# First convolution by region: three convolution stages one step apart

## What was changed

The unit of the first convolution becomes one region with all 32 image pairs (512 columns) instead of four image pairs over the whole width (448 columns). Step `s` of 51 holds the first convolution of region `s`, the depthwise convolution of region `s-1` and the pointwise one of region `s-2`; strided convolutions stand at the ends of certain steps. PSUM banks are handed out in turns of three. `G`, the split input `XS` and the depthwise output keep two slots, the input image rows `X` two as well. The residual copy to `GQ` is now one set of four DMAs for each region, on SyncE's queue, and the next row's image is loaded in six parts during the row. The depthwise matrices are built region by region.

```diff
-BC = 4
-CHUNKS = HALF // BC
+LAST_STEP = REGIONS + 1
+def strided_at(step):
+    found = [(gy, 0) for gy in range(GRID) if step == GRID * gy + 6]
+    return found + [(gy, 1) for gy in range(GRID) if step == min(GRID * gy + 9, LAST_STEP)]
...
-        X = sb("X", [KS, HALF, XW])
-        XS = sb("XS", [KS, 2, 2, BC, XW], F32R)
+        X = sb("X", [KS, 2, HALF, XW])
+        XS = sb("XS", [KS, 2, 2, HALF, HALO], F32R)
-        G = sb("G", [P, GRID, HALF, 3, RS])
+        G = sb("G", [P, 2, HALF, 3, RS])
...
+            for step in range(REGIONS + 1):
+                gy, g = step // GRID, step % GRID
+                if step < REGIONS:
+                    sp.wait_ge(c0_act, 3 * (step + 1))
+                    if gy and g < GRID - 1:
+                        sp.wait_ge(c1_mm, 2 * (gy - 1) + (1 if g + 1 < GROUPS[0][1] else 2))
                     for q in range(4):
+                        sp.dma_start(GQ[32 * q:32 * q + 32, g + 1, :],
+                                     G[q:P:4, step % 2, :, :, :].rearrange("p b t x -> p (b t x)")).then_inc(gx[step % 2], 16)
+                    if gy < GRID - 1 and g < 6:
+                        if g == 0:
+                            wait(sp, x_split, GRID * gy)
+                            sp.wait_ge(x_cleared, 2)
+                        image_rows(gy + 1, g // CIN, g % CIN)
+                if step >= 1:
+                    r = step - 1
+                    sp.wait_ge(dw_act, 3 * (r + 1))
+                    wait(sp, pw_mm, 3 * (r - 1))
+                    for q in range(4):
+                        sp.dma_start(DQ[32 * q:32 * q + 32, r % 2, :],
+                                     D[r % 2][q:P:4, :, :].rearrange("p t n -> p (t n)")).then_inc(dq[r % 2], 16)
...
+            for step in range(LAST_STEP + 1):
+                if step < REGIONS:
+                    first_gelu(step)
+                if step >= 10 and step % GRID == 3:
+                    second_gelu(step // GRID - 1)
+                if 1 <= step <= REGIONS:
+                    depthwise_gelu(step - 1)
+                if step >= 2:
+                    last_gelu(step - 2)
+                for gy, k in strided_at(step):
+                    strided_gelu(gy, k)
...
-            for gy in range(GRID):
-                for c in range(CHUNKS):
-                    first_conv(gy, c)
-                    if c == 0 and gy:
-                        second_conv(gy - 1)
-                    if c == 1 and gy:
-                        third_conv(gy - 1)
-                depthwise(gy, 0)
-                depthwise(gy, 1)
-                for g in range(GRID):
-                    if g + 2 < GRID:
-                        depthwise(gy, g + 2)
-                    pointwise(gy, g)
-                strided_conv(gy, 0)
-                strided_conv(gy, 1)
+            for step in range(LAST_STEP + 1):
+                if step < REGIONS:
+                    first_conv(step)
+                if step >= 10 and step % GRID == 3:
+                    second_conv(step // GRID - 1)
+                if step >= 11 and step % GRID == 4:
+                    third_conv(step // GRID - 1)
+                if 1 <= step <= REGIONS:
+                    depthwise(step - 1)
+                if step >= 2:
+                    pointwise(step - 2)
+                for gy, k in strided_at(step):
+                    strided_conv(gy, k)
```

More of the change, by code:

```diff
@@ L46, with bank_sets @@
 NP = GRID * CH * GRID
+GROUPS = ((0, 4), (4, 7))
+def strided_at(step):
+    found = [(gy, 0) for gy in range(GRID) if step == GRID * gy + 6]
+    return found + [(gy, 1) for gy in range(GRID) if step == min(GRID * gy + 9, LAST_STEP)]
+def bank_sets():
+    order = []
+    for step in range(LAST_STEP + 1):
+        if step < REGIONS:
+            order.append(("c0", step))
+        if 1 <= step <= REGIONS:
+            order.append(("dw", step - 1))
+        if step >= 2:
+            order.append(("pw", step - 2))
+        order += [("c1", x) for x in strided_at(step)]
+    return {job: 3 * (n % 2) for n, job in enumerate(order)}
 O_DW, O_BDW, O_PW, O_BPW = 0, 441, 490, 1078
@@ L85, in conv_phase @@
         W3 = sb("W3", [P, 2, 2, 96])
-        TAB = sb("TAB", [P, 2, O_PW])
-        TABR = sb("TABR", [P, REGIONS])
+        TAB = sb("TAB", [P, 3, O_BDW])
+        TBD = sb("TBD", [P, 3, REGIONS])
         TQ = sb("TQ", [P, 3, NP])
         TQB = sb("TQB", [P, 2, REGIONS])
-        BD = sb("BDW", [P, 3, GRID])
-        BP = sb("BPW", [P, 2, GRID])
         mY = sb("mY", [P, 3, HALO])
@@ L130, in conv_phase @@
         SCALED = 46
-        COPIED = SCALED + 1 + 15 + 2 + 2 + 4 + 4
+        COPIED = SCALED + 1 + 15 + 2 + 2 + 4 + 7
         TRANSPOSED = COPIED + 6
@@ L134, in conv_phase @@
         HALVES = ((0, NP // 2), (NP // 2, NP))
-        GROUPS = ((0, 4), (4, 7))
-        C1_BANKS = ((0, 1, 2, 7), (3, 4, 5, 6))
+        BANKS = bank_sets()
         x_cleared = sem("x_cleared")
@@ L157, in conv_phase @@
         g3 = sem("g3")
-        gx_pairs = sem("gx_pairs")
-        gx_last = tuple(sem(f"gx_last{i}") for i in range(3))
+        gx = (sem("gx_even"), sem("gx_odd"))
         dq = (sem("dq_even"), sem("dq_odd"))
@@ L175, in wait, with strided_banks @@
                 eng.wait_ge(s, n)
[L177 to L199, removed]
+        def strided_banks(gy, k):
+            base = BANKS["c1", (gy, k)]
+            return (base, base + 1, base + 2, 6 if base else 7)
         def residual(g, t):
@@ L206, in _, with image_rows @@
         def _(sp):
-            def rows(gy):
+            def image_rows(gy, h, c):
                 first, last = gy == 0, gy == GRID - 1
[L209 to L225, removed]
@@ L245, in _ @@
-            sp.wait_ge(wd_ok, REGIONS)
+                src = x[h * HALF:(h + 1) * HALF, c]
+                p = KLO * h + c * HALO
+                dst = X[:, gy % 2, :, 1:1 + SIDE]
+                sp.dma_start(dst[p + 1:p + 1 + RS], src[:, RS * gy:RS * gy + RS, :].rearrange("b y x -> y b x")).then_inc(x_loaded, 16)
+                if not first:
+                    sp.dma_start(dst[p:p + 1], src[:, RS * gy - 1:RS * gy, :].rearrange("b y x -> y b x")).then_inc(x_loaded, 16)
+                if not last:
+                    sp.dma_start(dst[p + HALO - 1:p + HALO],
+                                 src[:, RS * gy + RS:RS * gy + RS + 1, :].rearrange("b y x -> y b x")).then_inc(x_loaded, 16)
+                else:
+                    sp.dma_start(dst[p + HALO - 1:p + HALO],
+                                 zrow[0:1, :].unsqueeze(1).broadcast_to([1, HALF, SIDE])).then_inc(x_loaded, 16)
@@ new lines, in _ @@
+            sp.wait_ge(x_cleared, 1)
+            for h in range(2):
+                for c in range(CIN):
+                    image_rows(0, h, c)
+            for step in range(REGIONS + 1):
[4 more added lines that the diff above has]
+                        sp.wait_ge(c1_mm, 2 * (gy - 1) + (1 if g + 1 < GROUPS[0][1] else 2))
+                    for q in range(4):
+                        sp.dma_start(GQ[32 * q:32 * q + 32, g + 1, :],
[12 more added lines that the diff above has]
+                                     D[r % 2][q:P:4, :, :].rearrange("p t n -> p (t n)")).then_inc(dq[r % 2], 16)
@@ L246, in _ @@
+            sp.wait_ge(dq[1], 64 * (REGIONS // 2))
             load_attention_weights(sp.dma_start, a, Y1, next_loaded)
@@ L275, in _, with first_gelu, depthwise_gelu, last_gelu @@
             act.wait_ge(prep, PREP_DONE)
+            def first_gelu(r):
+                act.wait_ge(c0_mm, r + 1)
+                wait(act, dw_mm, r - 1)
+                wait(act, gx[r % 2], 64 * (r // 2))
+                for t in range(3):
+                    act.activation(G[:, r % 2, :, t, :], ps[:, BANKS["c0", r] + t, :].rearrange("p (b x) -> p b x", x=RS),
+                                   ACT.Gelu, bias=b0v[:, t // 2:t // 2 + 1]).then_inc(c0_act, 1)
+            def depthwise_gelu(r):
+                act.wait_ge(dw_mm, r + 1)
+                wait(act, dq[r % 2], 64 * (r // 2))
+                for t in range(3):
+                    act.activation(D[r % 2][:, t, :], ps[:, BANKS["dw", r] + t, :], ACT.Gelu,
+                                   bias=TBD[:, t, r:r + 1]).then_inc(dw_act, 1)
+            def last_gelu(r):
+                g = r % GRID
+                for t in range(3):
+                    act.wait_ge(pw_add, 3 * r + t + 1)
+                    if g:
+                        act.wait_ge(g3, 3 * r)
+                    src = residual(g, t).rearrange("p b (x k) -> p k b x", k=4)
+                    dst = GQ[:, g, NREG * t:NREG * t + NREG].rearrange("p (k b x) -> p k b x", k=4, b=HALF)
+                    act.activation(dst, src, ACT.Gelu).then_inc(g3, 1)
+            def strided_gelu(gy, k):
+                lo, hi = GROUPS[k]
+                act.wait_ge(c1_mm, 2 * gy + k + 1)
+                for q in range(4):
+                    src = ps[:, strided_banks(gy, k)[q], 0:P * (hi - lo)].rearrange("p (g b x) -> p g b x", g=hi - lo, b=HALF)
```

(157 more changed lines are left out.)

108 lines of the change are left out of this document (9 added, 99 removed).

## What the kernel has to compute

```python
x = gelu(bn(conv(x, w0, 1, 1), s0, b0))                    # 3 -> 12 channels, 3x3
# region layer: 7 x 7 regions of 16 x 16, each with its own weights
xr = x.reshape(B, C, G, h, G, w).transpose(0, 2, 4, 1, 3, 5).reshape(B, G * G * C, h, w)
y = gelu(bn(conv(xr, wdw, 1, 1, groups=G * G * C), sdw, bdw))   # depthwise 3x3
y = bn(conv(y, wpw, 1, 0, groups=G * G), spw, bpw)              # pointwise, 12 x 12 in a region
x = gelu(y + xr)                                                # residual
x = gelu(bn(conv(x, w1, 4, 0), s1, b1))                    # strided 4x4
x = gelu(bn(conv(x, w2, 2, 0), s2, b2))                    # strided 2x2
x = bn(conv(x, w3, 2, 0), s3, b3)                          # strided 2x2, 192 channels
```

## The kernel as it stood

| what | value |
|---|---|
| time, median of 3 runs | 2657.49 us (2656.01 to 2667.07) |
| time of the profiled execution | 2654.91 us |
| its span in the profile | 2653.1 us |
| PE busy in the span | 2347.1 us (88%) |
| DVE busy, ACT busy | 1289.9 us (49%), 1153.3 us (43%) |

### One profiled run, no edit

The page is one execution under the profiler, slowest core; times in us unless marked ns, Lnnn a source line. Parts: engine busy times, 40 slices in busy tenths (PEclk is TensorE's granted clock), DMA queues, the critical chain, the costliest instruction groups (busy, mean ns, idle before and its releaser), DMA issues.

```text
span 2653.1 us, 54243 instructions
## 1 busy us (share of the span) xinstructions
PE 2347.1 (88%) x20576; PEld 1613.0 (61%) x20576; DVE 1289.9 (49%) x3080; ACT 1153.3 (43%) x1722; POOL 134.7 (5%) x240
## 2 busy tenths in 40 slices
PE   2888979888897884279999999999999999999999
PEld 1655546454554444157777777777777777777776
DVE  5342423424233135455555555555555555555554
ACT  0354453535445230244454544445454454544444
POOL 3000000000000000200000000000000000000000
PEclk9998989999899895589999999999999999999999
DMA  5869797887978000300000000000000000000000
GB/s 27 120 88 134 85 139 91 114 118 90 141 89 124 1 0 0 105 1 2 3 1 2 1 1 2 1 2 1 2 1 1 2 1 2 1 1 2 1 2 3
DMA packets 85974, 99.87 MB, mean 38 GB/s; under 512 B 45425, under 2 KB 78226, under 8 KB 85855
## 3 DMA queue, kind: packets, MB, share of 16 engines
q1 hardware_dynamic: 54872, 68.96, 17.5%
q10 hardware_dynamic: 30985, 29.22, 9.7%
HBM read 18.58 MB, written 2.41 MB: 8 GB/s over the span
## 4 chain that ended last, share of the span: by engine, by line
PE 48%; ACT 6%; issue 2%; DVE 1%; SPq 0%; DMA 0%; ACTq 0%; POOL 0%; POOLq 0%; DVEq 0%
PE psf L1457 12%; PE psf L1447 11%; PE psf L1490 9%; PE psf L1471 7%; PE psf L1482 3%; PE psf L1463 2%; ACT L1546 1%; ACT L1541 1%; ACT C L1538 1%; PE psf L1487 1%; PE psf L1496 1%; ACT HF L1546 1%; PE psf L1499 1%; DVE ZT L1642 1%; SPq L1357 0%
## 5 line engine op out<-in xcount | busy, mean ns | idle before, releaser
L1546 ACT ACTIVATE HF<-psf 128x768 f32<-128x768 f32 x512 | 387.1, 808 | 258.8 <-PE psf L1447 258.4
L1457 PE MATMUL psf<-HF,CT 128*64 128x384 f32 x2048 | 386.8, 499 | 0.6 <-DVE YT L1612 0.6
L1447 PE MATMUL psf<-R,FD 64*128 64x384 f32 x3072 | 339.8, 352 | 7.9 <-ACT HF L1546 7.9
L1490 PE MATMUL psf<-FW,YT 128*128 128x384 f32 (+1 forms) x1280 | 292.9, 358 | 1.8 <-DVE LT L1628 1.8
L1490 PEld LDWEIGHTS psf<-FW,YT 128*128 128x128 f32 (+1 forms) x1280 | 211.7, 189 | 135.1 <-issue 133.1
L1471 PE MATMUL psf<-FW,ZT 128*128 128x192 f32 x1536 | 291.9, 325 | 0.7 <-DVE ZT L1642 0.7
L1447 PEld LDWEIGHTS psf<-R,FD 64*128 64x128 f32 x3072 | 256.9, 185 | 53.1 <-issue 37.2
L1471 PEld LDWEIGHTS psf<-FW,ZT 128*128 128x128 f32 x1536 | 259.2, 189 | 2.7 <-issue 1.8
L1639 DVE COPY ZS<-psf 128x384 f32<-128x384 f32 x256 | 142.6, 557 | 238.6 <-PE psf L1457 237.2
L1603 DVE TENSOR_TENSOR R<-psf,R 128x384 fp32r<-128x384 f32 x256 | 142.8, 558 | 236.1 <-ACT R L1532 236.1
L1532 ACT ACTIVATE R<-psf 128x384 fp32r<-128x384 f32 x256 | 125.7, 491 | 296.2 <-PE psf L1490 296.2
(11 more groups left out here) (254 smaller groups left out, 2710.1 us busy)
## 6 DMA issues: line engine op xcount, KB each, us to landing
GQ<-G ACTq DMA_DIRECT2D x84, 336.0 KB, 9.2
G<-Y SPq DMA_DIRECT2D x140, 192.0 KB, 6.8
DQ<-Y SPq DMA_DIRECT2D x56, 192.0 KB, 7.6
X<-in_x SPq DMA_DIRECT2D x42, 224.0 KB, 8.8
GQ<-G SPq DMA_DIRECT2D x28, 192.0 KB
GQ<-G SPq DMA_DIRECT2D x28, 96.0 KB
out_tokens<-fo SPq DMA_DIRECT2D x64, 36.8 KB
FW<-in_fw SPq DMA_DIRECT2D x1, 2304.0 KB, 14.2
```

Of the source, the lines that this page charges most:

```text
L1447: ins = mm(ps[:, HB + 2 * c + img, 0:HH], D[IMG[img], e % 2, pd, P * c:P * c + P], R[IMG[img], e % 2, pr, cols], start=(n == 0), stop=(n = ...
L1457: ins = mm(ps[IMG[img], ZB, 0:HH], CT[:, i // 2 % 2, c, IMG[img]], HF[:, 2 * (i % 2) + c, img, :], start=(c == 0), stop=(c == 1))
L1490: ins = mm(b[:, 0:HH], YT[0:rows, s, py, :], W1[0:rows, pw, HH * i:HH * i + HH], start=(n == 0), stop=(n == 4))
L1546: act.activation(HF[:, 2 * (i % 2) + c, :, :], ps[:, HB + 2 * c:HB + 2 * c + 2, 0:HH], ACT.Gelu_apprx_tanh).then_inc(h_act, 1)
```

## Measured

About level: a run takes 0.49% less time than it did.

The kernel takes 2642.35 us after the change (median of 20 runs, 2631.48 to 2657.37) against 2655.55 us before (20 runs, 2645.81 to 2667.07): ratio 0.9951, 95% interval 0.9934 to 0.9967. That is 13 us of the 95 that were forecast. The profiled execution of after took 2657.37 us, the slowest of its 20, and that of before 2654.91 us. The two traces thus show no gain at all, and are read here for where the time goes within the convolutions, not for the last ten microseconds. After, the convolutions run from 67.5 to about 883 us, where attention begins; before, from 67.7 to about 880 us.

A forecast was written before the change was run, and what follows sets the result against it. Transfers were taken as the limit, 12 us a step over TensorE's 10.8: 35 steps of 12 us, 14 of about 19.5 and some 10 us give about 700 instead of 795; 2657 - 95 = about 2560 us, range 2520 to 2605.

The forecast's parts named there:

- the 95 that were forecast: Whole kernel: 2657 us less 95 gives about 2560 us, as the convolutions take about 700 us instead of 795.
- the move of the depthwise output hides under the next region's first convolution: Convolutions: the next region's first convolution, 4.9 us, goes between the depthwise steps, so their output's move has cover.
- the forecast 151 us: Depthwise convolution: 49 undisturbed regions of 3.09 us are 151 us, against 181.7 us busy before.
- TensorE needs 663 us in the convolutions: Convolutions: 241 + 287 + 95 us and about 40 for the second and third strided convolutions, 10.8 us a step.
- its undisturbed 136 us: Pointwise convolution: 2.77 us undisturbed, 136 us in all.
- an unchanged 241 us: First convolution: columns kept (8 chunks of 448 are 7 regions of 512), no arithmetic removed, 241 us / 49 = 4.9 us.
- a step lasts as long as the longer of two streams: Convolution steps: 1.8 MB at 150 GB/s need 12 us, over TensorE's 10.8, so 35 steps take 12 us.
- the 14 steps with strided work: Convolution steps with strided work: near 10 us more of TensorE work in each, about 19.5 us a step.
- The strongest way to be slower: Convolutions: depthwise move lands behind residual and image copies on one queue; stage 875 us, kernel 2737 us; slower 0.04.

## Review

### Why the gain was 13 us and not 95

**Main cause.** The change puts every move of a step (residual copies, next image rows, depthwise output) on the one queue of SyncE, and the depthwise output lands too late in it. In the trace of the changed kernel TensorE has 8.8 us of other work between the moment when a region's depthwise output is ready and the pointwise matmuls that need it (404.1 to 412.9 us in one step); over the 49 regions the move had landed a mean 12.4 us after its data was ready, and TensorE stood idle for 77.2 us before the pointwise matmuls. With the image rows alone put on ScalarE's queue, same bytes and same order of the rest, the kernel took 2580.4 us instead of 2642.4, and the mean was 10.0 us; with the residual copies alone put there, 2592.7 us and 8.5 us. A second queue thus gives back 50 to 62 us of the 82 that were missing to the forecast of 2560 us. Putting the depthwise move at the front of the one queue gave nothing (2655.9 us): the pointwise stage gained 36 us of TensorE's time and the strided convolution lost 37. What was short is the one queue as a whole, and not the DMA engines, which carry the same 88.4 MB in all these kernels. Order is not free, though: with the image rows on ScalarE's queue, the depthwise move put first took 2620.5 us, 40 us more than without, and why is not settled. What inside the chip makes the same bytes take less packet time on two queues was not shown.

The Trainium skill, "DMA: Bandwidth & Descriptors", section "Issuing engines are not separate DMA queues", says that starting DMAs from several engines saves only the sequencer's time to issue them. The measurement differs here: over the 49 regions the depthwise move was issued a mean 0.9 us after its data was ready (3.0 us at most) and landed 11.6 us after that, and packets took 64% instead of 80% of the engines' time once the residual copies were on a second queue. With the depthwise move first in the one queue, the delay of its issue was 0.03 us, and the kernel gained nothing.

**Point by point.**

- That the move of the depthwise output hides under the next region's first convolution: this step failed. In the traces the waits for these moves before the pointwise matmuls were 48.0 us before the change and 76.8 us after it. Only the depthwise stage got what was forecast for it: its idle time fell from 44.5 to 2.8 us and its busy time from 181.7 to 154.1 us, near the forecast 151 us.
- That TensorE needs 663 us in the convolutions: too small by 49. It was busy for 711.6 of the 814 us from 68 us to attention. Two terms were mis-sized; their excess adds up to more than 49 us because the groups overlap. The pointwise stage was put at its undisturbed 136 us and took 175.6, mostly because behind the longer waits its matmuls run at a lowered clock: in 15 of the 49 regions the group took 4.1 to 5.3 us at a mean granted clock of 0.50 to 0.67, together 29 us more than 15 times the 2.78 us that a group took at full clock. The first convolution was put at an unchanged 241 us because its columns are the same in number; it took 261.7, because each matmul now reads 32 pieces of 16 elements. With contiguous operands, in a kernel that for this no longer computes the convolution, a group of nine slots took 2.39 us instead of 2.58, and the whole 239.4 us; how much of these 22 us the kernel would gain, one execution of 2632.3 us does not settle.
- That a step lasts as long as the longer of two streams, 12 us of transfers (1.8 MB at 150 GB/s) beside 10.8 us of TensorE's work: this is the step behind most of the error. The rate was somewhat lower: the queue moved 87.02 MB in 646 us of packet time, 135 GB/s, so 13.3 us a step. But the two streams do not run freely beside each other. The depthwise move starts only when its data is there, stands behind what was issued before it, and TensorE stands meanwhile. The sum allowed 1.2 us of waiting in 35 steps, 42 us, where the trace has 77 us before the pointwise stage and 102 us in all. It also put the 14 steps with strided work at 19.5 us, where its own terms (10.8 and 9.6 us) give 20.4, which is 13 us in all.
- The strongest way to be slower: its mechanism, the depthwise move landing behind residual and image copies on the shared queue, is what happened, in 22 of the 49 regions. It was priced as if it came in every step, at 17 us in 35 of them and 20 us in the others, and given a chance of 4%. Measured were steps of 10.6 us where no move was waited for, and one of 19.1 us around a wait of 5.6 us; in that mixture it took most of the gain and not more than the gain.

Together, in the two profiled executions: TensorE was busy for 690.0 us and idle for 122 before the change, busy for 711.6 us and idle for 102 after it. The change took 20 us of waiting away and added 22 us of work, and these two traces show no gain; the 13 us are the difference of the medians. The forecast had 663 us of work and 42 us of waiting.

On the clock, the group behind the wait of 5.63 us ran at a granted clock of 0.50, the lower of TensorE's two levels (1.2 of 2.4 GHz), until it was done. The Trainium skill, "TensorE: Matmul & The Clock Gate", section "HAM oscillation — how this bites in real kernels", describes a matmul kernel that waits for a DMA in each tile and finds the clock lowered each time it goes on. With that this trace agrees.

### What to carry to other kernels

When a change takes engines' waits away and moves all transfers to one queue, add up that queue by itself, with the small pieces at their own rate, and follow one transfer from "data ready" to "landed" through all that is issued ahead of it; a comparison of sums (bytes over bandwidth, work over engine) misses that. Try a second issuing queue before reordering the first: here a second queue gave back 50 to 62 us, while the order within one queue only chose who was late. And a wait for data costs twice on TensorE when the clock falls with it, as it did behind the wait of 5.63 us.

### What the runs showed of the hardware

- Taking 9.3 MB of image rows, in packets under 512 B, off a queue of 87 MB shortened that queue's packet time (the time of its packets, summed and divided by 16 engines) by 157 us, though the same 9.3 MB took 71 us of packet time on a queue of their own. Whether packets moved faster or only waited less is not shown.
- Longer pieces alone did not show up as less packet time, and longer pieces on two queues did: before, 25,280 packets of 512 B to 2 KB and two queues, 654 us (81.8% of 799 us); after, almost none of these packets and one queue, 646 us; with the residual copies put on ScalarE's queue, 515 us (64.2% of 802 us), each time for 88.4 MB.
- A first-convolution matmul slot on 512 columns took 0.287 us (2.58 / 9) from 32 pieces of 16 elements and 0.266 us from contiguous ones.
